# Values stacked through DRAM: one transfer out and six back, with the expert weights issued in the middle of a step

**Trace summary.** How to read it: one execution, slowest core, us unless ns; L and a number is a source line. 1 busy time by engine, 2 the same in 40 slices (tenths; PEclk the granted TensorE clock), 3 DMA queues, 4 the chain that set the end, 5 groups by cost and what they waited for, 6 DMA issues and landing times.

```text
span 359.3 us, 9610 instructions
## 1 busy us (share of the span) xinstructions
PE 262.1 (73%) x3619; PEld 217.9 (61%) x3619; DVE 186.2 (52%) x442; ACT 102.3 (28%) x375; POOL 147.6 (41%) x280
## 2 busy tenths in 40 slices
PE   0869567595994787975696823225999999999972
PEld 0757466584783666765584713214878888778851
DVE  1564345271673454554356032564577887777831
ACT  1112222131332222222232220100733455433430
POOL 2156081736390818191747513143033345452211
PEclk9998959587699595889579875555999999999997
DMA  7710715426187244356111114114002111121000
GB/s 196 211 60 22 265 44 178 130 81 258 34 305 275 67 164 162 121 184 236 62 42 35 49 30 151 39 37 115 2 18 75 48 43 43 47 60 44 16 10 3
DMA packets 14666, 35.60 MB, mean 99 GB/s; under 512 B 4095, under 2 KB 8428, under 8 KB 12445
## 3 DMA queue, kind: packets, MB, share of 16 engines
q10 hardware_dynamic: 2736, 17.88, 13.9%
q1 hardware_dynamic: 10220, 12.41, 12.1%
q0 software_dynamic: 1664, 4.71, 4.5%
HBM read 27.35 MB, written 4.23 MB: 88 GB/s over the span
## 4 chain that ended last, share of the span: by engine, by line
PE 34%; issue 33%; POOL 21%; DVE 6%; DMA 2%; POOLq 1%; ACTq 0%; ACT 0%; DVEq 0%
PE ps L905 14%; PE ps L919 12%; POOL kblk L431 7%; POOL rstd L404 2%; POOL row_rstd L419 2%; DMA tab<-in_table 2%; POOL hb L449 2%; POOL var_eps L399 2%; POOL rowbuf L442 2%; POOL vblk L456 1%; PE ps L891 1%; PE ps L805 1%; PE ps L833 1%; POOL rows L512 1%; PE ps L738 1%
## 5 line engine op out<-in xcount | busy, mean ns | idle before, releaser
L680 ACT ACTIVATE hidT<-ps,cur 128x64 f32<-128x64 f32 x208 | 45.4, 329 | 71.6 <-PE ps L905 70.3
L805 PE MATMUL ps<-vblk,probT 114*64 114x51 f32 (+3 forms) x528 | 26.9, 268 | 47.1 <-issue 39.8
L805 PEld LDWEIGHTS ps<-vblk,probT 114*64 114x64 f32 (+3 forms) x528 | 25.1, 179 | 49.4 <-issue 48.3
L905 PEld LDWEIGHTS ps<-zT,w_cur 128*64 128x64 f32 x1664 | 52.7, 142 | 2.3 <-issue 0.7
L905 PE MATMUL ps<-zT,w_cur 128*64 128x64 f32 x1664 | 52.9, 227 | 0.2 <-issue 0.2
L456 POOL TENSOR_TENSOR vblk<-vstack,tab 114x768 f32<-114x768 f32 x11 | 16.5, 1504 | 88.6 <-DMA vstack<-values 88.6
L919 PE MATMUL ps<-w_sb,hidT 128*64 x208 | 49.4, 382 | 2.4 <-DVE w_cur L1221 2.4
L922 PE MATMUL ps<-w_cur,hidT 128*64 128x256 f32 x208 | 49.4, 382 | 0.0
L529 POOL COPY cur<-cols_sb 128x12 f32 x26 | 15.3, 601 | 53.8 <-DVE yout L1255 32.5
L986 DVE SCALAR_TENSOR_TENSOR h<-zc,rstd,shift 114x256 f32<-114x256 f32 x11 | 6.4, 577 | 58.9 <-POOL rstd L404 58.9
L919 PEld LDWEIGHTS ps<-w_sb,hidT 128*64 128x64 f32 x208 | 26.6, 137 | 15.7 <-issue 4.7
(11 more groups left out here) (124 smaller groups left out, 412.0 us busy)
## 6 DMA issues: line engine op xcount, KB each, us to landing
w_sb<-in_w ACTq DMA_DIRECT2D x16, 1024.0 KB, 6.8
xin<-in_x SPq DMA_DIRECT2D x32, 108.0 KB
vstack<-values SPq DMA_DIRECT2D x99, 32.0 KB
token_rows<-rowbuf SPq DMA_DIRECT2D x10, 231.6 KB
vstack<-values SPq DMA_DIRECT2D x99, 6.0 KB
b_sb<-in_expert_b SPq DMA_DIRECT2D x1, 1024.0 KB, 6.2
tokw_in<-in_tok_w ACTq DMA_DIRECT2D x1, 768.0 KB, 4.0
wqk_sb<-in_wqk SPq DMA_DIRECT2D x1, 512.0 KB
```

The costliest lines, as they stand in the source:

```text
L680: nc.scalar.activation(hidT[:, t % 2, k, w * WIN:(w + 1) * WIN], p_hid[w][:, k * WIN:(k + 1) * WIN], ACT.Relu, bias=cur[:, t % RING, w, 2 ...
L805: ins = nc.tensor.matmul(p_o[q0:q1, g * PER_TILE * VW:(g * PER_TILE + heads) * VW], probT[0:rows_g, g, i * TT + q0:i * TT + q1], vblk[0:ro ...
L905: ins = nc.tensor.matmul(p_hid[w][lo:lo + WIN, m * WIN:(m + 1) * WIN], w1_cur[:, w, k, m * P + lo:m * P + lo + WIN], zT[:, t % 2, k, w * W ...
```

**Old kernel.**

| | us |
|---|---|
| median of 3 runs | 360.39 |
| profiled execution, its time | 361.12 |
| profiled execution, its span | 359.3 |
| TensorE matmul busy | 262.1 (73%) |
| VectorE busy | 186.2 (52%) |
| GpSimd busy | 147.6 (41%) |
| ScalarE busy | 102.3 (28%) |

**Reference program.**

```python
h = embed(x)                                   # 32 images, 38 tokens each, 256 wide
h = h + attn(layernorm(h))                     # 16 heads of 16, causal
h = h + experts(layernorm(h))                  # 8 experts, each token goes to one

def attn(x, W, b):
    qkv = jnp.einsum('btc,oc->bto', x, W) + b
    q, k, v = jnp.split(qkv, 3, axis=-1)
    ...
    att = jnp.einsum('bhtd,bhsd->bhts', q, k) / math.sqrt(D)
    att = jnp.where(causal, att, -jnp.inf)
    att = jax.nn.softmax(att, axis=-1)
    y = jnp.einsum('bhts,bhsd->bhtd', att, v)
    return y.transpose(0, 2, 1, 3).reshape(B, T, C)
```

**Patch.** The 114 rows of `values` go to a DRAM buffer in one transfer. Once this has landed, six transfers read them back into `vstack`: for each of three copies one of rows 0 to 31 and one of rows 32 to 37 of all three images. `values` is free again once the store has landed. The sync engine does this ahead of the load of the input tile t + 4 instead of after it. ScalarE issues the weights of expert t before the exponentials of its step instead of at the step's end.

```diff
+    values_dram = nc.dram_tensor("value_rows", (TILES * TT, D), F32)
...
-        V_COPIES = 16 * PER_TILE * PER_TILE * len(V_PARTS)
+        V_COPIES = 16 * PER_TILE * len(V_PARTS)
...
             def stack_values(t):
 
+                tile_rows = values_dram[t * TT:(t + 1) * TT, :]
                 sp.wait_ge(s_values, t + 1)
+                sp.dma_start(tile_rows, values[:, :]).then_inc(s_vput, 16)
+                sp.wait_ge(s_vput, 16 * (t + 1))
                 if t > 0:
                     sp.wait_ge(s_v, t)
-                for r in range(PER_TILE):
-                    for i in range(PER_TILE):
-                        for a, b in V_PARTS:
-                            sp.dma_start(vstack[r * T + a:r * T + b, i, :],
-                                         values[i * T + a:i * T + b, :]).then_inc(s_vstack, 16)
+                for a, b in V_PARTS:
+                    for r in range(PER_TILE):
+                        sp.dma_start(vstack[r * T + a:r * T + b, :, :],
+                                     tile_rows.rearrange("(i k) d -> k i d", i=PER_TILE)[a:b]).then_inc(s_vstack, 16)
...
             for t in range(TILES):
+                stack_values(t)
                 if t + 4 < TILES:
                     load_x(t + 4)
-                stack_values(t)
...
                 act.wait_ge(s_vp, t + 1)
                 if t > 0:
-                    act.wait_ge(s_vstack, V_COPIES * t)
+                    act.wait_ge(s_vput, 16 * t)
...
                 if t + 2 < TILES:
                     x_out(t + 2)
+                if t < EXPERTS:
+                    load_expert(t)
                 exps(t)
...
                     xn_out(t - 1)
-                if t < EXPERTS:
-                    load_expert(t)
```

More of the change, by code:

```diff
@@ L269, in attention_tower @@
         s_values = sem("values_kept")
+        s_vput = sem("values_in_dram")
         s_vstack = sem("values_stacked")
```

**Outcome.** The edit saved 11.7% of the run time.

The changed kernel took 318.68 us (median of 4 runs, 315.18 to 319.65) against 360.2 us for the kernel before (median of 4, 359.84 to 360.71). The ratio is 0.8829, with a 95% interval of 0.8761 to 0.8897.

The account below looks back on a forecast made before the run. The prediction took stacking of the values to bound the attention stage. From 360.4 us it took 47 for ten shorter turns and 5 for the first stacking, and added 4 for unseen stalls: 312 us, range 299 to 328.

Parts of the forecast that it names:

- The limit of the kernel before: Attention stage: stacking the values bounds it; a 17.3 us turn is 1.5 vblk, 12.0 issues and 3.7 landing.
- The attention stage after: Ten attention turns go from 17.04 to about 12.3 us, TensorE's own work then being the limit; saves 47 us.
- The first stacking: The first stacking of values, 29.1 to 46.2 us before, ends about 5 us sooner.
- stalls not seen: An allowance of 4 us taken off the expected saving.
- The path of the values: From the value projection's end through store, reads and vblk: about 13.2 us.
- What the weights do to the new transfers: Weight loads leave the last copies' landing but touch the reads in a shorter turn; little allowed for either.
- The way to a slower kernel: Round trip collides with 2 MB of weights a turn, landings over 7 us, turn past 17.3: about 365 us; chance 0.03.
- The smaller count: Sync queue: 7 issues a tile, at 0.7 us each, where 18 were.
- The overlap with the turn before: Next values wait only for the store, so their path may overlap most of a turn; 11.2 us would do.
- The clock: TensorE's own 12.3 us a turn perhaps a little less, with fewer pauses at a lower clock; no separate size.

**Why the prediction was right.**

The main cause of the outcome: the sync queue issued 18 transfers per tile for 12.0 us, and they stood in a closed loop with `vblk`, GpSimd's masking of the stacked values into the operand of the attention (1.5 us), and the landing of the last copy (1.2 us without weights just issued, up to 5.7 us with them). The change opened this loop in two ways, each of which was measured alone. With the new stacking but the weights and input loads at their old places the kernel took 331.83 us, 30 us less than before; with only the weights moved it took 339.22 us, 23 us less. Together they gave 41.5 us, less than the sum, because each shortens the same waits. In the ten turns from the first attention matmul to the eleventh tile's, TensorE's waits for `vblk` fell from 39.8 to 8.4 us and its busy time from 124.0 to 109.5 us.

- **The limit of the kernel before: right.** The forecast took a turn, from one `vblk` to the next, of 17.3 us as 12.0 of issues, 3.7 of landing and 1.5 of `vblk`. But it took the landing as given, and that length came from the weights: in tiles without weight loads the last copy landed 1.2 us after its issue and turns took 14.66 us, against 18.1 us with weights. That showed in the trace of before and was not read from it.
- **The attention stage after: right in kind, 0.6 us a turn short.** The forecast was turns of 12.3 us, TensorE's own work, and they took 12.9 us, ten turns 128.9 us. Here luck helped: the 12.3 us came from spreading 39.8 us of waits over eight turns, but only eight of the ten turns had such a wait. Outside the waits TensorE spent 13.1 us a turn before the change. After it that was 12.05 us (over ten turns 14.5 us less of matmuls, at a higher clock, and 4.4 us more of other waits), and 0.84 us of waits for `vblk` came on top. The first stacking ended 6.0 us sooner, where 5 were forecast. The forecast added 4 us for stalls not seen; the turns took 6 us more than forecast and the part behind them 1.6 us more, and the forecast of 312 us came out at 318.68 (the profiled run, the fastest, at 315.18).
- **The path of the values: mis-sized both ways.** Forecast were 3.7 us for issue and landing of the store, 0.7 us for each issue and 3.7 us for the last landing, 13.2 us from the values' evacuation to the end of `vblk`. Without weights in flight (the first tile of the kernel with the new stacking alone) the store took 0.3 + 2.0 us, six reads 2.3 us in all, the last landing 1.5 us and the whole path 8.0 us. With weights in flight, the changed kernel's store landed after 4.9 to 6.5 us in four tiles (2.9 and 3.6 us in two others) and the reads 5.9 to 7.4 us after their last issue where `vblk` waited for them; the whole path of tile 3 took 15.9 us. Then `vblk` came too late, in five of eleven tiles.
- **What the weights do to the new transfers, of which the forecast said "they touch the reads; I allow little for either": the step that failed.** With all weights loaded after the attention stage, ten turns took 116.4 us and nothing waited for the copies, so the weights cost the changed kernel 12.5 us. With the weights at the step's end, ahead of the store, it landed only after 6.6 to 8.8 us; their new place is worth 13 us. The order of the input loads against the stacking shows no effect: put back alone, the ratio to before was 0.882 against 0.8829, each with an interval of about 1% either way.
- **The way to a slower kernel: its condition came in part, its price was too high.** The forecast gave about 365 us, with turns over 17.3 us, if each landing took over 7 us. With the new stacking and the weights at the step's end the store's landing took 6.6 to 8.8 us in every tile stored behind weights, and the reads' 5.5 to 7.8 us in every second of them; still the turns took 14.9 us in the mean and the kernel 331.83 us.
- **The smaller count: right.** With the same bytes read back from DRAM in 18 transfers instead of 6 the kernel took 330.25 us, 11.6 us more.
- **The overlap with the turn before: over-weighted.** The forecast counted on the next values waiting only for the store. When they waited for all copies as before, the kernel took 321.52 us, a ratio of 0.8889 (0.8763 to 0.9015) that does not tell it from the changed kernel's 0.8829, and the ten turns took 4.5 us more.
- **The clock: seen in part.** The forecast allowed "a little less with fewer pauses". PE was busy 124.0 us for the same matmuls before and 109.5 us after, at a mean granted clock of 0.78 and 0.90 of 2.4 GHz. In the changed kernel 48 matmuls of the attention take 2.88 us at 1.2 GHz after a wait of 3.64 us, and 1.70 us at 2.4 GHz where they had not waited. The 14.5 us are about a third of the gain in the ten turns. No run changed the clock by itself; that the shorter waits raised it is read from such rows, and fits the kernel with the weights last, which had no wait for `vblk`, a mean of 0.95 and 102.5 us busy.

The Trainium skill, page "DMA: Bandwidth & Descriptors", section "Issuing engines are not separate DMA queues", says that transfers from all issuing engines run on the same DMA engines and interleave. This case agrees: weights issued by ScalarE stretch the landing of the sync queue's store from 2.0 to as much as 8.8 us. The same section calls the issuing time "usually small relative to the DMA itself". Here it isn't: 12.0 us of issues stood against 1.2 us of undisturbed landing.

The same page, section "Anatomy of one DMA — SWDGE (gpsimd) path", puts a DMA's fixed cost at about 2.0 us, for transfers issued by GpSimd. Those here are issued by the sync engine; the store without weights in flight lands after 2.0 us, close to it, but the last read landed after 1.5 us and the last small copy from SBUF to SBUF after 1.2 us, both less.

**What to carry to other kernels.**

When an engine issues many small transfers between two uses of one buffer, add up the queue's issue time: if issues, last landing and consumer close a loop as long as the turn, fewer issues or a cheaper kind shorten the turn until the next limit, even at the price of a round trip through DRAM. Here the queue was relieved of some 9 us of issues a tile, and the turn got 4.15 us shorter, from 17.04 to 12.89 us, with TensorE's own work at 12 us a turn. A bulk load on another queue belongs to that sum: place it where no short transfer that something waits for is about to start, and compare turns with and without it in the trace before predicting. What a long wait costs TensorE is the wait and the slower matmuls after it.

**What the runs showed of the hardware that was not expected.**

- The time that an issue held the sync queue differed with the kind of transfer. From SBUF to SBUF the median was 697 ns, from DRAM to SBUF 331 ns for reads three times as large and 312 ns for those of the same size, from SBUF to DRAM 265 ns for the whole tile of 114 KB. No run here shows why.
- Two weight loads of 1 MB in flight, which in the changed kernel take 7.6 us from issue to landing (median), stretch the landing of small transfers on another engine's queue: the store of 114 KB lands after 4.9 to 6.5 us in four tiles instead of 2.0, or after 6.6 to 8.8 us in the kernel that issues the weights at the step's end, and the last read after 5.9 to 7.4 us instead of 1.5. Which DMA engines the small transfers sat on was not looked at, so what makes them wait there stays open.
